# First iteration of the second attention with both units' products interleaved; feed-forward parts and the last head in another order

## The chip, the cores and the metric

One core of one Trainium2 chip runs the whole program. The metric is the device time of one execution in microseconds, the median of three.

## The reference

Two layers on x of shape (2, 1024, 512). Each adds an attention and a feed-forward part of the same normalized input.

```python
xn = _layernorm(x)
x = x + _L0_attn_ref(xn, ...) + _L0_ffn_ref(xn, ...)
xn = _layernorm(x)
x = x + _L1_attn_ref(xn, ...) + _L1_ffn_ref(xn, ...)

# layer 0 feed-forward: I = 1376
g, u = _qlinear(xn, gate...), _qlinear(xn, up...)      # int weights, scales, rank-32 term
out = _qlinear(silu(g) * u, down...)
# layer 1 feed-forward
h = relu(xn @ up_w) ** 2                               # 1024 wide
out = _layernorm(h @ down_w + moe_out @ fc2_w) * ln_gamma + ln_beta
# layer 1 attention: 32 heads of 128
q, k, v = silu(xn @ qkv_w.T)
for each block: scores = (q k^T) * decay; o = scores v + (q * q_decay) state
                state = state * block_decay + (k * k_decay)^T v
out = (sigmoid(xn @ gate_w.T) * norm_w * rmsnorm(o)) @ out_w.T
```

## The kernel before

Matrix products run in three passes of 16-bit halves (hi in float16, lo in bfloat16). Layer 0 and the second feed-forward go through the 2048 tokens in four blocks of 512; the first block, and in places the last, is written out, the others are a loop. The second attention runs 64 iterations, one for each head and batch. An iteration projects in two units, UA (queries and keys) and UB (values and gates), each with seven products of half-size blocks whose partial results are copied out and added; it does the scores, states and attention of the iteration before, and the output products of the one before that. The four engines each run their own order and meet at semaphores. Iteration 0 has only projections, so one unit's seven products follow one another with the copies between them; after iteration 63 comes one with only the attention, and then the last outputs, the row factors, and the final scaling.

Of the kernel before, what the change touches and what calls it, by code (L numbers as in the profile page):

```python
# [13 lines left out]
ALU = mybir.AluOpType  # L14
# [4 lines left out]
P = 128  # L19
D = 512  # L20
# [229 lines left out]
def phase_layer0(nc, t, sem, sb, bank, x_sb, xnT_hi, xnT_lo, ident, region, w1, norm1, key_dram):  # L250
# [137 lines left out]
    with nc.Block() as block:  # L388
# [309 lines left out]
        def _(pe):  # L698
# [22 lines left out]
            def block_of_tokens(j):  # L721
# [7 lines left out]
                wait(pe, scaled_done, TPB * j)  # L729
                split_products(bank[XA][:], [p for k in range(KT) for p in passes(  # L730
                    Ah[:, k * P:(k + 1) * P], Al[:, k * P:(k + 1) * P], xh[k], xl[k])]).then_inc(xa_done, 1)
                for o in range(OT0):
                    rows = slice(o * P, (o + 1) * P)
                    if o < 2:
                        wait(pe, x_done, TPB * j)
# [119 lines left out]
class TokenSums:  # L855
# [23 lines left out]
    def make(self, pool, b, kk, tmp, turns, free, want):  # L879


        tt, step = self.nc.gpsimd.tensor_tensor, self.step
        early = [self.block(part, kk, b, False) for part in range(2)]
        late = [self.block(part, kk, b, True) for part in range(2)]
        early2 = [self.block(part, 2 + kk, b, False) for part in range(2)]
        late2 = [self.block(part, 2 + kk, b, True) for part in range(2)]
        f, g = tmp[:, 0, :], tmp[:, 1, :]

        def done(ins):
            ins.then_inc(step, 1)  # L890
            self.steps += 1
            hold(pool, step, self.steps, turns)

        def split(c, src):
            hi, lo = (self.sum[part][:, b, c, kk, :] for part in range(2)) if c is not None else early
            done(self.nc.gpsimd.tensor_copy(hi, src))
            done(tt(lo, src, hi, ALU.subtract))

        done(tt(f, early2[0], early[0], ALU.subtract))
        done(tt(g, early2[1], early[1], ALU.subtract))  # L900
        done(tt(f, f, g, ALU.add))
        split(2, f)
        done(tt(f, early[0], late[0], ALU.subtract))
        done(tt(g, early[1], late[1], ALU.subtract))
        done(tt(f, f, g, ALU.add))
        split(0, f)
        done(tt(g, early2[0], f, ALU.subtract))
        done(tt(g, g, early2[1], ALU.add))
        split(1, g)
        done(tt(f, late2[0], g, ALU.subtract))  # L910
        done(tt(f, f, late2[1], ALU.add))
        hold(pool, free, want, turns)
        split(None, f)
# [16 lines left out]
def phase_norm1_ffn1(nc, t, sem, sb, bank, x_sb, xnT_hi, xnT_lo, ident, w1, y_place, hw, norm, xsums, spill):  # L930
# [47 lines left out]
    def dve_tail_factors(dve, j):  # L978
# [5 lines left out]
        norm_factors(nc, dve, ystep, c + 2 * TPB, small, mv, TPB, ysd, j + 1)  # L984
# [17 lines left out]
    with nc.Block() as block:  # L1002
# [14 lines left out]
        def _(pool):  # L1017
# [5 lines left out]
            def block_of_tokens(j):  # L1023
                for o in range(OT1):
                    hold(pool, sq_done, OT1 * j + o + 1, pool_turns)
                    hold(pool, down_mm, TPB * j, pool_turns)
                    nc.gpsimd.tensor_scalar(h_hi[:, o, :], sq[:, o % 2, :], 1.0, 0.0, ALU.mult, ALU.add).then_inc(h_hi_done, 1)
                if j == 0:
                    pool.wait_ge(norm.xn_done, NT)
# [3 lines left out]
                if j == 2:  # L1033
                    pool.wait_ge(norm.lo_done, NT)
                xsums.make(pool, j // 2, j % 2, xsum_tmp, pool_turns, up_mm, OT1 * (j + 1))

            block_of_tokens(0)
            hw.sums(pool, UA, 0, pool_turns)
            block_of_tokens(1)
            hw.lo_part(pool, UA, 0, pool_turns)  # L1040
            block_of_tokens(2)
            hw.sums(pool, UB, 0, pool_turns)
            block_of_tokens(3)

        @block.scalar
        def _(act):
# [34 lines left out]
            with act.Fori(1, NBLK) as j:  # L1081
                act_tail_sqrt(act, j - 1)
                act_tail_rows(act, j - 1)
                block_of_tokens(j)

        @block.vector
        def _(dve):
# [23 lines left out]
            def block_of_tokens(j):  # L1111
# [22 lines left out]
            with dve.Fori(1, NBLK) as j:  # L1134
                dve_tail_factors(dve, j - 1)
                dve_tail_rows(dve, j - 1)
                block_of_tokens(j)

        @block.tensor
        def _(pe):  # L1140
# [6 lines left out]
            def block_of_tokens(j):  # L1147
# [59 lines left out]
    return x1_done, act_tail_sqrt, act_tail_rows, dve_tail_factors, dve_tail_rows, (ystep, YSTEPS * NBLK, yvar, ysd, NBLK)  # L1207


def phase_attn1(nc, t, sem, sb, bank, x_sb, xnT_hi, xnT_lo, region, y, hw, ffn1_tail, xsums, spill):  # L1210
# [36 lines left out]
    x1_done, act_tail_sqrt, act_tail_rows, dve_tail_factors, dve_tail_rows, row_norm = ffn1_tail  # L1247
# [34 lines left out]

    def prod(i, u, block):

        return 14 * i + 7 * u + ISSUED[u].index(block) + 1

    FIRST, MIDDLE, LAST = range(1, 4)

    def copies(i, u, n):
        return 6 * i + 3 * u + n  # L1290

    C11, C22, C12 = range(3)
    JOINED = (C11, C22, C12), (C22, C11, C12)

    def adds(i, u, n):
        return 6 * i + 3 * u + JOINED[u].index(n) + 1

# [27 lines left out]
    with nc.Block() as block:  # L1325
        @block.sync
        def _(sp):
# [36 lines left out]
            def odd(i, h, more=True):  # L1364
# [13 lines left out]
                turn_values(i, 1, 0)  # L1378
# [3 lines left out]
            load_decay(0)  # L1382
            sp.wait_ge(x1_done, NT)
            spill.store(sp, NBLK - 1)
            even(0, 0, after=False)
# [6 lines left out]
            turn_values(NIT - 1, 1, 1)  # L1392
            turn_keys(NIT - 1, 1)
# [10 lines left out]
        def _(pool):  # L1404
# [27 lines left out]
            def even(i, h, after=True):  # L1432
# [5 lines left out]
                hw.lo_part(pool, UB, h, pool_turns)  # L1438
# [57 lines left out]
        def _(act):  # L1496
            def copy_out(i, b, u, n, dst):

                act.wait_ge(prod_done, prod(i, u, (A11, S2, S3)[n - 1]))
                nc.scalar.activation(dst, bank[X_BANK[b][u]][:], ACT.Copy).then_inc(copy_done, 1)  # L1500
# [39 lines left out]
            def values(i, b, n):  # L1540
# [3 lines left out]
                else:  # L1544
                    act.wait_ge(prod_done, prod(i, UB, A22))
                    wait(act, v_lo_done, 2 * i)
                    src = bank[X_BANK[b][UB]][:]
# [7 lines left out]
            def scores_hi(a, n):  # L1555
                act.wait_ge(pm_done, 2 * a + n + 1)
                nc.scalar.activation(p_hi[:, half(n)], bank[SC_BANK][:], ACT.Copy).then_inc(p_hi_done, 1)
# [15 lines left out]
            def iteration(i, b, h, project=True, attend=True, after=True, before=True, more=True):  # L1573

                a, first = i - 1, project and not after
                if before:
                    squares(a - 1, 1)
                if project:
                    copy_out(i, b, UA, FIRST, q_f[:, half(1)])
                if first:  # L1580
                    act_tail_sqrt(act, NBLK - 1)
                if after:
                    values_hi(i - 1, 1)
                if before:
                    gated_hi(a - 1, 1)
                if project:
                    queries(i, b, 1)
                    copy_out(i, b, UA, MIDDLE, q_f[:, half(0)])
                    queries_hi(i, b, 1)
                    if b == 0 and after:  # L1590
                        hw.act_hi(act, UB, h)
                    wait(act, kd_lo_done, 2 * i - 1)
                    copy_out(i, b, UA, LAST, k_f[:, half(0)])
                if first:
                    act_tail_rows(act, NBLK - 1)
                if after:
                    gates(i - 1, 1 - b, 1)
                if attend:
                    scores_hi(a, 0)
                if project:  # L1600
                    scaled_queries_hi(i, b, 1)
                    keys(i, b, 0)
                    keys(i, b, 1)
                    keys_hi(i, b, 0)
                if after:
                    gates(i - 1, 1 - b, 0)
                if project:
# [507 lines left out]
```

## Time and profile before

| | |
|---|---|
| time, median of three | 2466.7 us (2466.36 to 2468.99) |
| the profiled execution | 2463.39 us |
| its span | 2461.2 us |
| TensorE busy | 2357.1 us (96%) |
| VectorE busy | 1783.3 us (72%) |
| ScalarE busy | 1446.7 us (59%) |
| GpSimd busy | 1521.0 us (62%) |
| granted TensorE clock, mean | 0.994 |

```profile
## 2 busy tenths in 40 slices
PE   7999989998899999999999999999999999999995
DVE  8677654444677777777777777777777777777777
ACT  6345422223566666666666666666666666666663
POOL 3344335555766666777666667667777666667664
```

The span is cut into 40 equal slices of 61.5 us, and each digit is the busy share of one in tenths. Layer 0 is roughly the first six slices, the second feed-forward the next four, and the second attention begins near 596 us. PE is TensorE, DVE VectorE, ACT ScalarE, POOL GpSimd.

### The profile page before, as it was taken

The numbers are of one execution on the slowest core, as the hardware profiler recorded it, in microseconds if no ns is written. First come the engines' busy times: TensorE is split into PE (matmuls) and PEld (weight loads), VectorE is DVE, ScalarE is ACT, GpSimd is POOL, SyncE is SP. The second block draws the span as 40 slices with busy tenths as digits, with TensorE's granted clock in tenths as the row PEclk, the third lists the DMA queues.
The fourth block names the chain that finished last, engine by engine and source line by source line (L and its number), as shares of the span: only waits on it lengthen the run. The fifth ranks groups of instructions, "written<-read, shape, count | busy, mean of one in ns | idle before, by whom it ended". The sixth has DMA issues, their size and how long they took to land.

```text
span 2461.2 us, 49712 instructions
## 1 busy us (share of the span) xinstructions
PE 2357.1 (96%) x15265; PEld 1262.0 (51%) x15564; DVE 1783.3 (72%) x3023; ACT 1446.7 (59%) x2480; POOL 1521.0 (62%) x1311
## 2 busy tenths in 40 slices
PE   7999989998899999999999999999999999999995
PEld 3544444443455555555555555555555555555553
DVE  8677654444677777777777777777777777777777
ACT  6345422223566666666666666666666666666663
POOL 3344335555766666777666667667777666667664
PEclk9999999999999999999999999999999999999998
DMA  8001010100322222222222222222222222222233
GB/s 263 16 23 30 26 26 1 43 17 3 84 61 65 63 65 59 59 70 69 65 63 67 59 63 64 63 63 59 65 67 67 65 67 61 59 64 63 67 85 120
DMA packets 347492, 151.17 MB, mean 61 GB/s; under 512 B 296096, under 2 KB 317600, under 8 KB 346944
## 3 DMA queue, kind: packets, MB, share of 16 engines
q1 hardware_dynamic: 345344, 146.52, 24.2%
q10 hardware_dynamic: 2112, 4.19, 0.5%
q8 instruction: 19, 0.31, 0.1%
q14 instruction: 17, 0.14, 0.0%
HBM read 75.13 MB, written 8.40 MB: 34 GB/s over the span
## 4 chain that ended last, share of the span: by engine, by line
PE 72%; DVE 2%; issue 1%; ACT 1%; POOL 0%; SPq 0%; DMA 0%; DVEq 0%
PE bank L1881 46%; PE bank L1873 26%; POOL y_sum L1476 0%; DVE y_sum L1760 0%; DVE y_sum L991 0%; DVE y_sum L1866 0%; DVE y_small L160 0%; ACT y_sum L975 0%; DMA kT_lo<-region 0%; SPq L1338 0%; POOL v_lo L1424 0%; DVE x_sb L1737 0%; ACT w_hi L834 0%; PE bank L2034 0%; ACT region L1500 0%
## 5 line engine op out<-in xcount | busy, mean ns | idle before, releaser
L1760 DVE TENSOR_TENSOR y_sum<-bank,y_sum 128x512 f32<-128x512 f32 x512 | 343.7, 682 | 93.1 <-PE bank L1873 93.1
L1881 PE MATMUL bank<-xnT_hi,w_hi 128*128 128x512 f16 x1024 | 388.1, 379 | 8.3 <-ACT region L1525 3.6
L1881 PE MATMUL bank<-xnT_hi,w_lo 128*128 128x512 f16 x1024 | 388.1, 379 | 6.6
L1873 PE MATMUL bank<-ow_hi,x_sb 128*128 128x512 f16 x1024 | 387.4, 379 | 5.1 <-DVE x_sb L1754 1.7
L1407 POOL TENSOR_TENSOR region<-region 128x512 bf16<-128x512 f32 x128 | 161.9, 1265 | 370.8 <-ACT region L1529 370.8
L1881 PE MATMUL bank<-xnT_lo,w_hi 128*128 128x512 bf16 x898 | 340.3, 379 | 0.0
L1881 PE MATMUL bank<-xsum_hi,w_hi 128*128 128x512 f16 x768 | 292.6, 381 | 5.7 <-ACT region L1500 5.0
L1881 PE MATMUL bank<-xsum_hi,w_lo 128*128 128x512 f16 x768 | 292.1, 380 | 5.0
L838 POOL TENSOR_TENSOR w_lo<-w_stage,w_hi 128x1792 bf16<-128x1792 f32 x64 | 229.8, 3591 | 78.2 <-ACT w_hi L834 78.1
L1881 PE MATMUL bank<-xsum_lo,w_hi 128*128 128x512 bf16 x673 | 256.4, 381 | 0.0
L1500 ACT ACTIVATE region<-bank 128x512 f32<-128x512 f32 x256 | 152.7, 597 | 153.4 <-PE bank L1881 151.3
L1424 POOL TENSOR_TENSOR v_lo<-region,v_hi 128x512 bf16<-128x512 f32 x128 | 148.2, 1158 | 71.2 <-ACT v_hi L1553 71.2
L1430 POOL TENSOR_TENSOR x_sb<-x_sb,region 128x512 f32<-128x512 f32 x128 | 162.3, 1268 | 39.5 <-ACT region L1567 39.5
L1873 PE MATMUL bank<-ow_lo,x_sb 128*128 128x512 bf16 x479 | 181.5, 379 | 0.0
L1414 POOL TENSOR_TENSOR region<-region,k_decay 128x512 f32<-128x512 f32 x128 | 163.4, 1276 | 22.3 <-POOL region L1407 16.1
L1567 ACT ACTIVATE region<-bank 128x512 f32<-128x512 f32 x128 | 76.4, 597 | 151.5 <-PE bank L1873 147.7
L1881 PEld LDWEIGHTS bank<-xnT_hi,w_lo 128*128 128x128 bf16 x1024 | 100.2, 98 | 120.8
L1873 PE MATMUL bank<-x_sb 128*128 128x128 f16 (+1 forms) x1536 | 158.8, 219 | 1.7 <-DVE y_sum L1760 1.5
L1873 PEld LDWEIGHTS bank<-ow_hi,x_sb 128*128 128x128 f16 (+1 forms) x1024 | 100.3, 98 | 111.2 <-DVE y_sum L1760 4.1
L1500 ACT ACTIVATE gate<-bank 128x512 f32<-128x512 f32 x128 | 76.4, 597 | 135.5 <-PE bank L1881 131.4
L1881 PEld LDWEIGHTS bank<-xnT_hi,w_hi 128*128 128x128 f16 x1024 | 100.2, 98 | 108.7 <-issue 3.6
L1693 DVE TENSOR_TENSOR region<-bank,region 128x512 f32<-128x512 f32 x128 | 88.1, 689 | 93.0 <-PE bank L1881 78.2
(258 smaller groups left out, 5837.8 us busy)
## 6 DMA issues: line engine op xcount, KB each, us to landing
w_stage<-proj_w_dram SPq DMA_DIRECT2D x128, 256.0 KB, 2.8
ow_stage<-out_w_dram SPq DMA_DIRECT2D x32, 256.5 KB, 2.7
w_stage<-w_dram SPq DMA_DIRECT2D x24, 224.0 KB, 2.5
x_spill<-x_sb SPq DMA_DIRECT2D x4, 1024.0 KB, 4.4
x_sb<-x_dram SPq DMA_DIRECT2D x3, 1024.0 KB, 11.3
region<-gate_q_dram SPq DMA_DIRECT2D x5, 512.0 KB, 10.0
region<-up_q_dram SPq DMA_DIRECT2D x5, 512.0 KB, 9.3
region<-down_q_dram SPq DMA_DIRECT2D x5, 512.0 KB, 4.6
```

The source lines that it names most:

```text
L838: self.nc.gpsimd.tensor_tensor(self.lo[:, u], self.stage[:], self.hi[:, u], ALU.subtract).then_inc(self.done[u], 1)
L1407: nc.gpsimd.tensor_tensor(k_lo[:, b, half(n)], k_f[:, half(n)], k_hi[:, b, half(n)], ALU.subtract).then_inc(k_lo_done, 1)
L1414: nc.gpsimd.tensor_tensor(chunks4(k_f[:, half(n)]), chunks4(k_f[:, half(n)]), k_decay[:].unsqueeze(1).broadcast_to([P, CPH, CH]), ALU.mult ...
L1424: nc.gpsimd.tensor_tensor(v_lo[:, half(n)], v_f[:, half(n)], v_hi[:, half(n)], ALU.subtract).then_inc(v_lo_done, 1)
L1430: nc.gpsimd.tensor_tensor(ssum[:, cols], ssum[:, cols], sq, ALU.add).then_inc(ss_done, 1)
L1500: nc.scalar.activation(dst, bank[X_BANK[b][u]][:], ACT.Copy).then_inc(copy_done, 1)
L1567: nc.scalar.activation(sq, bank[O_BANK[n]][:], ACT.Square).then_inc(sq_done, 1)
L1693: nc.vector.tensor_tensor(dst, src, joined, ALU.add).then_inc(add_done, 1)
L1760: nc.vector.tensor_tensor(yt, bank[C_BANK[n % 2]][:], yt, ALU.add).then_inc(y_done, 1)
L1873: mm = nc.tensor.matmul(out, w, a, start=start and n == 0, stop=stop and n == len(pairs) - 1)
L1881: mm = nc.tensor.matmul(out[:], w, a, start=n == 0 and not onto, stop=n == len(pairs) - 1, skip_group_check=onto)
```

## The change

In layer 0's down projection the rank products and the main product of the first tile run over all but the last two tiles of h first, and then over those two; the low-rank product of each tile is issued one tile later. In the second feed-forward the down product waits for each tile of h_lo on its own; the normalization rows of the former block move behind the up products; GpSimd does the last block's beta additions and first sums ahead of its h_hi conversions; the second unit's first weights are split earlier. Iteration 0 of the second attention interleaves the products of both units, UB in the spare banks 5, 7 and 6, with new orders on ScalarE and VectorE; iteration 1 waits for other events; clearing y moves from GpSimd to VectorE. The last attention-only iteration is written out in another order on all engines. The loop over the heads keeps its order.

```diff
-                for o in range(OT0):
-                    wait(pe, h_lo_done, upto(j, o))
-                    A = slice(GU_COLS + o * R3, GU_COLS + (o + 1) * R3)
-                    for n, (w, a) in enumerate(passes(Ah[:, A], Al[:, A], h_hi[:, o, :], h_lo[:, o, :])):
-                        mm = nc.tensor.matmul(bank[HA][0:R3, :], w, a, start=(o == 0 and n == 0),
-                                              stop=(o == OT0 - 1 and n == 2))
-                mm.then_inc(xa_done, 1)
-                for i in range(TPB):
+                def down_rank(os):
+                    for o in os:
+                        wait(pe, h_lo_done, upto(j, o))
+                        A = slice(GU_COLS + o * R3, GU_COLS + (o + 1) * R3)
+                        for n, (w, a) in enumerate(passes(Ah[:, A], Al[:, A], h_hi[:, o, :], h_lo[:, o, :])):
+                            mm = nc.tensor.matmul(bank[HA][0:R3, :], w, a, start=(o == 0 and n == 0),
+                                                  stop=(o == OT0 - 1 and n == 2))
+                    if o == OT0 - 1:
+                        mm.then_inc(xa_done, 1)
+
+                def down_main(i, os):
                     ts = slice(i * P, (i + 1) * P)
-                    if i < 2:
-                        wait(pe, gs_done, upto(j, OT0 - 1))
-                    else:
-                        wait(pe, scaled_done, TPB * j + i - 1)
-                    split_products(bank[OUT_MAIN[i % 2]][:], [(a[:, o, ts], w0["down"][:, o, :]) for o in range(OT0)
-                                                              for a in (h_hi, h_lo)]).then_inc(dm_done, 1)
+                    if os[0] == 0:
+                        if i < 2:
+                            wait(pe, gs_done, upto(j, OT0 - 1))
+                        else:
+                            wait(pe, scaled_done, TPB * j + i - 1)
+                    for o in os:
+                        for n, a in enumerate((h_hi, h_lo)):
+                            mm = nc.tensor.matmul(bank[OUT_MAIN[i % 2]][:], a[:, o, ts], w0["down"][:, o, :],
+                                                  start=(o == 0 and n == 0), stop=(o == OT0 - 1 and n == 1))
+                    if os[-1] == OT0 - 1:
+                        mm.then_inc(dm_done, 1)
+
+                def down_low(i):
+                    ts = slice(i * P, (i + 1) * P)
                     wait(pe, stack_done, 3 * j + 3)
                     if i >= 2:
                         wait(pe, xl_done, TPB * j + i - 1)
                     nc.tensor.matmul(bank[OUT_LOW[i % 2]][:], stack[2][:, ts], w0["B"][0:R3, 2 * INT0P:],
                                      start=True, stop=True).then_inc(dl_done, 1)
+
+                down_rank(range(OT0 - 2))
+                down_main(0, range(OT0 - 2))
+                down_rank(range(OT0 - 2, OT0))
+                down_main(0, range(OT0 - 2, OT0))
+                for i in range(1, TPB):
+                    down_main(i, range(OT0))
+                    down_low(i - 1)
+                down_low(TPB - 1)
...
+            inner_hi(0)
+            add_beta(0)
+            sum_tokens(0)
             hw.sums(pool, UA, 0, pool_turns)
-            block_of_tokens(1)
+            inner_hi(1)
+            add_beta(1)
+            sum_tokens(1)
             hw.lo_part(pool, UA, 0, pool_turns)
-            block_of_tokens(2)
+            inner_hi(2)
+            add_beta(2)
+            pool.wait_ge(norm.lo_done, NT)
+            sum_tokens(2)
             hw.sums(pool, UB, 0, pool_turns)
-            block_of_tokens(3)
+            add_beta(3)
+            xsums.make_early(pool, 1, 1, xsum_tmp, pool_turns)
+            inner_hi(3)
+            xsums.make_late(pool, 1, 1, xsum_tmp, pool_turns, up_mm, OT1 * 3)
+            hw.lo_part(pool, UB, 0, pool_turns)
...
                 hi_part(j, lat_hi, lat_mm, LAT_BANK, lat_hi_done, exp_mm, LT1)
+                if not (isinstance(j, int) and j == 0):
+                    act_tail_rows(act, j - 1)
...
+            act.wait_ge(fc2_mm, TPB * NBLK)
+            hw.act_hi(act, UB, 0)
...
                     n = TPB * j + i + 1
+                    if not (isinstance(j, int) and j == 0):
+                        dve_tail_rows(dve, j - 1, range(i, i + 1))
                     wait(dve, down_mm, n)
                     wait(dve, routed_done, n)
-                    wait(dve, x1_done, TPB * j)
+                    if not (isinstance(j, int) and j == 0):
+                        dve.wait_ge(x1_done, n - TPB)
...
             with dve.Fori(1, NBLK) as j:
+                dve_tail_moments(dve, j - 1)
                 dve_tail_factors(dve, j - 1)
-                dve_tail_rows(dve, j - 1)
                 block_of_tokens(j)
...
-                    if i == 0:
-                        wait(pe, h_lo_done, OT1 * (j + 1))
                     wait(pe, y_done, TPB * j + max(i - 1, 0))
-                    products(bank[DOWN_BANK[i % 2]][:], [p for o in range(OT1) for p in passes(
-                        h_hi[:, o, ts], h_lo[:, o, ts], *w1_tile(W1_DOWN, o, D, 0, D))]).then_inc(down_mm, 1)
+                    for o in range(OT1):
+                        if i == 0:
+                            wait(pe, h_lo_done, OT1 * j + o + 1)
+                        for n, (w, a) in enumerate(passes(h_hi[:, o, ts], h_lo[:, o, ts], *w1_tile(W1_DOWN, o, D, 0, D))):
+                            mm = nc.tensor.matmul(bank[DOWN_BANK[i % 2]][:], w, a, start=(o == 0 and n == 0),
+                                                  stop=(o == OT1 - 1 and n == 2))
+                    mm.then_inc(down_mm, 1)
...
+    SPARE_X, SPARE_Y, SPARE_Z, LAST_SC = 5, 7, 6, 1
...
+    ISSUED_FIRST = ((UA, A11), (UA, A12), (UA, S2), (UB, A11), (UA, S3), (UB, A12), (UA, S1), (UB, S2), (UA, A22), (UA, S4),
+                    (UB, S3), (UB, S1), (UB, A22), (UB, S4))
...
+        return (SPARE_X, SPARE_Y, SPARE_Z) if at_start(i) and u == UB else (X_BANK[b][u], Y_BANK[b][u], Z_BANK[b][u])
...
             load_decay(0)
+            even(0, 0, after=False)
             sp.wait_ge(x1_done, NT)
             spill.store(sp, NBLK - 1)
...
-            pool.wait_ge(x1_done, NT)
-            for b in range(2):
-                nc.gpsimd.memset(y[:, b * NTB:(b + 1) * NTB, :], 0.0).then_inc(y_done, 1)
...
+            copy_out(0, 0, UA, FIRST, q_f[:, half(1)])
+            act_tail_sqrt(act, NBLK - 1)
+            copy_out(0, 0, UA, MIDDLE, q_f[:, half(0)])
+            queries(0, 0, 1)
+            queries_hi(0, 0, 1)
+            copy_out(0, 0, UA, LAST, k_f[:, half(0)])
+            copy_out(0, 0, UB, FIRST, gate[:, 0, half(1)])
+            act_tail_rows(act, NBLK - 1)
+            scaled_queries_hi(0, 0, 1)
+            copy_out(0, 0, UB, MIDDLE, gate[:, 0, half(0)])
+            keys(0, 0, 0)
+            keys(0, 0, 1)
+            keys_hi(0, 0, 0)
+            queries(0, 0, 0)
+            copy_out(0, 0, UB, LAST, v_f[:, half(0)])
+            queries_hi(0, 0, 0)
+            keys_hi(0, 0, 1)
+            decayed_keys_hi(0, 0)
+            scaled_queries_hi(0, 0, 0)
+            values(0, 0, 0)
+            decayed_keys_hi(0, 1)
+            values(0, 0, 1)
+            values_hi(0, 0)
...
+            values_hi(a, 1)
+            squares(a - 1, 1)
+            gated_hi(a - 1, 1)
+            scores_hi(a, 0)
+            gates(a, 1, 1)
+            scores_hi(a, 1)
+            gates(a, 1, 0)
             act.wait_ge(prod_done, 14 * NIT)
             x1_load(1)
-            iteration(NIT, 0, None, project=False)
+            states_hi(a, 0)
+            states_hi(a, 1)
+            for n in range(2):
+                squares(a, n)
+                gated_hi(a, n)
...
+            def clear_y(b):
+                nc.vector.memset(y[:, b * NTB:(b + 1) * NTB, :], 0.0).then_inc(y_done, 1)
...
+                    clear_y(0)
...
+            dve_tail_moments(dve, NBLK - 1)
+            sum_up(0, 0, UA, C11, q_f[:, half(1)])
             dve_tail_factors(dve, NBLK - 1)
-            iteration(0, 0, 0, attend=False, before=False)
+            queries_lo(0, 0, 1)
+            scaled_queries(0, 0, 1, 0)
+            sum_up(0, 0, UB, C11, gate[:, 0, half(1)])
+            sum_up(0, 0, UA, C22, k_f[:, half(0)])
+            scaled_queries_lo(0, 0, 1)
+            dve_tail_rows(dve, NBLK - 1, range(1))
+            sum_up(0, 0, UA, C12, q_f[:, half(0)])
+            dve_tail_rows(dve, NBLK - 1, range(1, 2))
+            queries_lo(0, 0, 0)
+            scaled_queries(0, 0, 0, 0)
+            sum_up(0, 0, UB, C22, v_f[:, half(0)])
+            scaled_queries_lo(0, 0, 0)
+            sum_up(0, 0, UB, C12, gate[:, 0, half(0)])
+            dve_tail_rows(dve, NBLK - 1, range(2, TPB))
...
+            gated_lo(a - 1, 0)
+            gated(a - 1, 0, 1)
+            mask_scores(a, 0, HEADS - 1)
+            add_out(a - 1, 0, 0)
+            gated_lo(a - 1, 1)
+            scores_lo(a, 0)
+            mask_scores(a, 1, HEADS - 1)
+            add_out(a - 1, 0, 1)
+            scores_lo(a, 1)
+            for n in range(2, 5):
+                add_out(a - 1, 0, n)
+            states(a, 0)
+            add_out(a - 1, 0, 5)
+            states_lo(a, 0)
+            states(a, 1)
+            add_out(a - 1, 0, 6)
+            states_lo(a, 1)
+            add_out(a - 1, 0, 7)
+            gated(a, 1, 0)
+            gated_lo(a, 0)
+            gated(a, 1, 1)
+            gated_lo(a, 1)
             rms_variance(0)
-            for n in range(NOUT):
-                add_out(NIT - 1, 1, n)
-                if n == 1:
-                    rms_factors(0)
-                if n == 5:
-                    rms_variance(1)
+            add_out(a, 1, 0)
+            rms_factors(0)
+            for n in range(1, 4):
+                add_out(a, 1, n)
+            rms_variance(1)
+            add_out(a, 1, 4)
             rms_factors(1)
+            for n in range(5, NOUT):
+                add_out(a, 1, n)
...
+                        pe.wait_ge(qd_lo_done, 2)
...
+            product_1(0, 0, UA, 0)
+            product_2(0, 0, UA)
+            product_6(0, 0, UA)
+            product_1(0, 0, UB, 0)
+            product_7(0, 0, UA)
+            product_2(0, 0, UB)
+            product_5(0, 0, UA)
+            product_6(0, 0, UB)
+            product_4(0, 0, UA)
+            product_3(0, 0, UA)
+            product_7(0, 0, UB)
+            product_5(0, 0, UB)
+            product_4(0, 0, UB)
+            product_3(0, 0, UB)
...
+            a, head = NIT - 1, HEADS - 1
+            output(a - 1, 0, head)
+            scores(a, 1, 0)
+            scores(a, 1, 1)
+            for n in range(1, 6):
+                output(a - 1, n, head)
+            update(a, 1, 0)
+            output(a - 1, 6, head)
+            output(a - 1, 7, head)
+            update(a, 1, 1)
+            attention(a, 1, 0)
+            pe.wait_ge(y_done, Y0 + NOUT * a)
+            attention(a, 1, 1)
             sum_squares(0)
-            for n in range(4):
-                output(NIT - 1, n, HEADS - 1)
+            for n in range(3):
+                output(a, n, head)
```

## Rows read from the trace of the kernel before

**Rows 1.** Waits of PE, whole span: waited for: us in total, times, longest us.

```profile
PE bank L769 <- DVE h_lo L656: 7.0, 3, 2.5
...
PE bank L1144 <- DVE h_lo L1108: 5.3, 4, 1.3
...
PE bank L1144 <- DVE y_sum L1104: 3.8, 2, 2.3
```

**Rows 2.** Waits of PE from 590 to 660 us, the start of the second attention.

```profile
PE bank L1881 <- ACT region L1500: 6.1, 4, 3.9
PE bank L1881 <- ACT region L1525: 3.6, 2, 2.7
...
PE bank L1881 <- DVE region L1693: 1.8, 1, 1.8
```

**Rows 3.** Windows in the tail: stretch, us, PE busy (count), PEclk, DMA, GB/s.

```profile
2400.00:2420.00 20.00, 16.46 (x132) 1.00 0.41 127
2420.00:2440.00 20.00, 14.68 (x136) 1.00 0.16 32
```

More of the change, by code:

```diff
@@ L728, in block_of_tokens @@
                     pe.wait_ge(chunk_done, A_READY)
-                wait(pe, scaled_done, TPB * j)
+                wait(pe, scaled_done, TPB * j - 1 if not first else 0)
                 split_products(bank[XA][:], [p for k in range(KT) for p in passes(
@@ L877, in operands @@
         return [(self.sum[0][:, b, product - 4, kk, :], self.sum[1][:, b, product - 4, kk, :]) for kk in range(2)]
[L879 to L886, printed above, removed]
-        f, g = tmp[:, 0, :], tmp[:, 1, :]
[L889 to L911, printed above, removed]
@@ new lines, in done, with split, sums_of, make_early @@
+    def done(self, pool, ins, turns):
+        ins.then_inc(self.step, 1)
+        self.steps += 1
+        hold(pool, self.step, self.steps, turns)
+    def split(self, pool, dst, src, turns):
+        self.done(pool, self.nc.gpsimd.tensor_copy(dst[0], src), turns)
+        self.done(pool, self.nc.gpsimd.tensor_tensor(dst[1], src, dst[0], ALU.subtract), turns)
+    def sums_of(self, b, c, kk):
+        return [self.sum[part][:, b, c, kk, :] for part in range(2)]
+    def make_early(self, pool, b, kk, tmp, turns):
+        tt = self.nc.gpsimd.tensor_tensor
+        early, early2 = ([self.block(part, k, b, False) for part in range(2)] for k in (kk, 2 + kk))
+        f, g = tmp[:, 0, :], tmp[:, 1, :]
+        self.done(pool, tt(f, early2[0], early[0], ALU.subtract), turns)
+        self.done(pool, tt(g, early2[1], early[1], ALU.subtract), turns)
+        self.done(pool, tt(f, f, g, ALU.add), turns)
+        self.split(pool, self.sums_of(b, 2, kk), f, turns)
@@ new lines, in make_late @@
+    def make_late(self, pool, b, kk, tmp, turns, free, want):
+        tt = self.nc.gpsimd.tensor_tensor
+        early, early2 = ([self.block(part, k, b, False) for part in range(2)] for k in (kk, 2 + kk))
+        late, late2 = ([self.block(part, k, b, True) for part in range(2)] for k in (kk, 2 + kk))
+        f, g = tmp[:, 0, :], tmp[:, 1, :]
+        self.done(pool, tt(f, early[0], late[0], ALU.subtract), turns)
+        self.done(pool, tt(g, early[1], late[1], ALU.subtract), turns)
+        self.done(pool, tt(f, f, g, ALU.add), turns)
+        self.split(pool, self.sums_of(b, 0, kk), f, turns)
+        self.done(pool, tt(g, early2[0], f, ALU.subtract), turns)
+        self.done(pool, tt(g, g, early2[1], ALU.add), turns)
+        self.split(pool, self.sums_of(b, 1, kk), g, turns)
+        self.done(pool, tt(f, late2[0], g, ALU.subtract), turns)
+        self.done(pool, tt(f, f, late2[1], ALU.add), turns)
@@ L912, in make @@
         hold(pool, free, want, turns)
-        split(None, f)
+        self.split(pool, early, f, turns)
 class Spill:
@@ L1571, in gated_hi, with iteration @@
                 nc.scalar.activation(g_hi[:, half(n)], bank[O_BANK[n]][:], ACT.Copy).then_inc(g_hi_done, 1)
-            def iteration(i, b, h, project=True, attend=True, after=True, before=True, more=True):
-                a, first = i - 1, project and not after
+            def iteration(i, b, h, before=True, more=True):
+                a = i - 1
                 if before:
                     squares(a - 1, 1)
[L1578 to L1583, printed above, removed]
+                copy_out(i, b, UA, FIRST, q_f[:, half(1)])
+                values_hi(i - 1, 1)
@@ L1584, in iteration @@
                 if before:
                     gated_hi(a - 1, 1)
[L1586 to L1607, printed above, removed]
-                    if b == 1 and more:
-                        act.wait_ge(prod_done, prod(i, UA, S4))
-                        hw.act_hi(act, UA, h + 1)
-                    wait(act, g_done, 2 * i - 2)
-                    copy_out(i, b, UB, FIRST, gate[:, b, half(1)])
-                    queries(i, b, 0)
-                    queries_hi(i, b, 0)
@@ L1627, in iteration @@
-                if attend:
-                    states_hi(a, 1)
-                if project and b == 1:
+                queries(i, b, 1)
+                copy_out(i, b, UA, MIDDLE, q_f[:, half(0)])
+                queries_hi(i, b, 1)
+                if b == 0:
+                    hw.act_hi(act, UB, h)
+                wait(act, kd_lo_done, 2 * i - 1)
+                copy_out(i, b, UA, LAST, k_f[:, half(0)])
+                gates(i - 1, 1 - b, 1)
+                scores_hi(a, 0)
+                scaled_queries_hi(i, b, 1)
@@ new lines, in iteration @@
+                keys(i, b, 0)
+                keys(i, b, 1)
+                keys_hi(i, b, 0)
+                gates(i - 1, 1 - b, 0)
+                if b == 1 and more:
+                    act.wait_ge(prod_done, prod(i, UA, S4))
+                    hw.act_hi(act, UA, h + 1)
+                wait(act, g_done, 2 * i - 2)
+                copy_out(i, b, UB, FIRST, gate[:, b, half(1)])
+                queries(i, b, 0)
+                queries_hi(i, b, 0)
+                if after_start(i):
+                    act.wait_ge(spill.last_done, 16)
@@ L1760, in add_out, with iteration @@
                 nc.vector.tensor_tensor(yt, bank[C_BANK[n % 2]][:], yt, ALU.add).then_inc(y_done, 1)
-            def iteration(i, b, h, project=True, attend=True, before=True):
+            def clear_y(b):
+                nc.vector.memset(y[:, b * NTB:(b + 1) * NTB, :], 0.0).then_inc(y_done, 1)
+            def iteration(i, b, h, before=True):
                 a, o, ab = i - 1, i - 2, 1 - b
-                first = project and not attend
-                attend_head = h if b else (h - 1 if h is not None else HEADS - 1)
+                attend_head = h if b else h - 1
                 if before:
@@ L1787, in iteration @@
                     add_out(o, b, 3)
[L1788 to L1794 removed]
+                scores_lo(a, 0)
+                scaled_queries_lo(i, b, 1)
+                sum_up(i, b, UA, C12, q_f[:, half(0)])
                 if before:
@@ L1895, in product_2 @@
+                product(bank[banks(i, b, u)[0]], u, b, A11).then_inc(prod_done, 1)
             def product_2(i, b, u):
-                if u == UA:
-                    wait(pe, add_done, adds(i - 1, UB, C12))
-                else:
+                if u == UB and not at_start(i):
                     pe.wait_ge(qd_lo_done, 2 * i + 2)
-                product(bank[Y_BANK[b][u]], u, b, A12).then_inc(prod_done, 1)
+                elif u == UA and not at_start(i) and not after_start(i):
+                    pe.wait_ge(add_done, adds(i - 1, UB, C12))
@@ L2029, in sum_squares @@
+                product_4(i, b, UB)
+                product_2(i, b, UB)
+                product_3(i, b, UB)
+                attention(a, ab, 1)
             def sum_squares(b):
```

296 lines of the change are left out of this document (143 added, 153 removed).

## The prediction

> TensorE bounds this kernel: it is busy for 2357.1 of 2461.2 us, and the loop over the heads has nothing to give. The change removes no matrix work, so it can only shrink TensorE's idle time, about 104 us in all, at the few places it touches.
>
> The feed-forward parts. TensorE waits 7.0 us for the last h_lo halves ahead of the first down projection (three times), 5.3 us for the same thing in the second feed-forward (four times), and 3.8 us because VectorE, busy with the former block's normalization, is late with the first relu [rows 1]. The change lets the products of the tiles that are already there run ahead of the late ones (18 matmuls, 3.9 us at the 0.216 us from one start to the next, against waits of at most 2.5 us), and moves the normalization rows behind the up products. I expect 14 of these 16.1 us back.
>
> The start of the second attention. The three largest waits there are 6.1, 3.6 and 1.8 us, 11.5 us together: TensorE waits for copies and activations of one unit's chain of seven products [rows 2]. With the second unit's products between them most of these waits are filled, but iteration 1 must now wait for the last scaled queries, a chain of some seven VectorE and ScalarE steps of 0.6 to 0.7 us, and clearing y moves to VectorE. I count 8 us.
>
> The tail. Between 2400 and 2440 us TensorE idles for 3.5 + 5.3 = 8.9 us [rows 3]. The reordering fills part of it, but what follows, sums into y, factors and the final scaling, is a VectorE queue that stays as long. I count 4 us.
>
> The sum is 14 + 8 + 4 = 26 us: 2466.7 - 26 is about 2441 us.
>
> The strongest way to the other side: GpSimd's beta additions and early sums, some 10.7 us, now stand ahead of the last block's h_hi conversions and stall the up products, while the clearing of y holds VectorE ahead of the states, so that both give back more than the waits yield, and the time is about 2474 us.
>
> I predict 2441 us, between 2431 and 2454 us, with chances of 0.94 for faster, 0.04 for the same and 0.02 for slower.

## The result and the profile after

The changed kernel takes 2446.85 us (median of 4, 2442.66 to 2449.13) against 2466.53 us: 19.7 us less, ratio 0.9916 with a 95% interval of 0.9899 to 0.9934. The forecast was 2441 us, between 2431 and 2454 us.

The profiled executions are only 14.3 us apart (2463.39 and 2449.13 us): that of before was quick for its kernel (mean granted clock 0.994), and that of after is the slowest of its four (0.991). So the stages below add up to 14.2 us and not to 19.7 us.

The head of the page after:

```profile
span 2447.0 us, 49726 instructions
## 1 busy us (share of the span) xinstructions
PE 2359.8 (96%) x15265; PEld 1265.2 (52%) x15564; DVE 1803.5 (74%) x3025; ACT 1446.1 (59%) x2480; POOL 1528.1 (62%) x1309
```

The number of matmuls (15265) is that of before, so the difference is idle time and clock. Both traces show 15564 weight loads, one for each matmul in the traces that are complete, so 299 matmul records are missing in each; busy times are compared here only between traces with the same count. The waits of TensorE after, over the whole span (waited for: us in total, times, longest):

```profile
PE bank L2004 <- DVE y_sum L1870: 9.1, 5, 5.0
PE bank L1194 <- PEq L388: 8.6, 1, 8.6
PE bank L701 <- DVE s L685: 4.1, 3, 1.4
```

The first line belongs to the tail, where TensorE waits for VectorE's sums into y; it was 3.0 us before. All three waits of [rows 1] are gone: no h_lo wait is left in either feed-forward, and none for the relu. But the wait at the hand-over from layer 0 (the line of PEq L388) was 4.1 us before and is 8.6 us now, and the one at the start of layer 0's blocks (s L685) went from 2.0 to 4.1 us. At the start of the second attention, 585 to 660 us, where [rows 2] had 11.5 us:

```profile
PE bank L2004 <- issue: 2.7, 1, 2.7
PE bank L2004 <- DVE x_sb L1834: 2.6, 1, 2.6
PE bank L2012 <- ACT region L1599: 2.5, 1, 2.5
PE bank L2012 <- DVE region L1803: 1.9, 1, 1.9
```

The last of them, 1.9 us, is at 604.16 us, ahead of the last of iteration 0's 14 products, and is the only stall left in that iteration, which had 8.3 us of stalls before; it is the wait of 1.8 us in [rows 2], so that one stayed. The first three come in iteration 1, which had 6.3 us of stalls before and has 7.8 us now.

The tail after, in windows like those of [rows 3] (stretch, us, PE busy, PEld, DVE, ACT, POOL, PEclk, DMA, GB/s):

```profile
2415.00:2420.00 5.00, 4.58 (x23) 2.70 (x25) 3.85 (x14) 2.93 (x5) 1.26 (x1) 0.79 0.00 0
2420.00:2425.00 5.00, 5.00 (x20) 3.51 (x20) 1.28 (x4) 0.12 (x1) 1.26 (x1) 0.50 0.00 0
2425.00:2430.00 5.00, 3.08 (x8) 0.81 (x6) 4.53 (x9) 4.50 (x8) 3.79 (x4) 0.69 0.00 0
```

The granted clock falls to half, 1.2 GHz, in the middle of the last outputs and stays there from 2417.9 to 2428.1 us. Before, every window of this part up to 2442 us shows 1.00.

Cut at fixed instructions, the two traces give the stages. The marks are the starts of the first matmul of the second feed-forward, the first projection, the first output product, the last projection and the first sum of squares, and the end of the span.

| stage, us | before | after | difference |
|---|---|---|---|
| up to the second feed-forward | 350.1 | 349.6 | -0.5 |
| second feed-forward | 245.8 | 235.6 | -10.2 |
| attention, up to the first output product | 63.3 | 57.4 | -5.9 |
| the heads, up to the last projection | 1752.6 | 1752.6 | 0.0 |
| up to the sums of squares | 21.1 | 19.2 | -2.0 |
| to the end | 28.2 | 32.5 | +4.3 |

The second feed-forward is the largest piece. Of layer 0's expected gain almost nothing arrived, and the tail lost time. TensorE in the second and third stage, before (stretch, us, PE busy, PEclk, DMA, GB/s):

```profile
350.14:595.97 245.83, 231.92 (x1192) 0.99 0.06 21
595.97:659.28 63.31, 48.42 (x265) 0.95 0.28 67
```

And after:

```profile
349.63:585.25 235.62, 230.50 (x1192) 0.99 0.06 22
585.25:642.67 57.42, 47.44 (x265) 0.94 0.33 73
```

In the feed-forward the idle time fell from 13.9 to 5.1 us, in the start of the attention from 14.9 to 10.0 us.

Two of the waits left in iteration 1, 2.6 and 2.7 us, end right after VectorE has caught up with work that stood in its queue behind the clearing of y. VectorE there:

```profile
618.50 3.47 DVE L1873 MEMSET y_sum<- 128x4096 f32 x1 [0.80 <-issue]
...
623.18 0.68 DVE L1834 TENSOR_TENSOR x_sb<-bank,x_sb 128x512 bf16<-128x512 f32 x1
...
627.84 3.47 DVE L1873 MEMSET y_sum<- 128x4096 f32 x1 [0.80 <-issue]
631.23 0.63 DVE L1853 TENSOR_TENSOR x_sb<-x_sb 128x512 bf16<-128x512 f32 x1
```

And TensorE:

```profile
624.01 0.83 PE L2004 MATMUL bank<-region 128*128 128x128 f16 x12 [2.56 <-DVE x_sb L1834]
631.96 0.49 PE L2004 MATMUL bank<-x_sb 128*128 128x128 f16 x6 [2.73 <-issue]
```

L1834 makes the low halves of the scores and L1853 those of the states; TensorE goes on 0.15 and 0.10 us after they end. Before, GpSimd cleared y, and neither wait is there. No run moves the clearing alone, so what it costs is read from the trace and not shown by a run.

### The profile page after: what moved, and what is told of

Read it like the earlier page. It is cut to its first block, busy times and chain, and to the rows that moved or that the text cites. A ratio compares the mean times of both kernels' runs of the same rounds, so it can differ in the third digit from the quotient of the medians.

```text
span 2447.0 us, 49726 instructions
## 1 busy us (share of the span) xinstructions
PE 2359.8 (96%) x15265; PEld 1265.2 (52%) x15564; DVE 1803.5 (74%) x3025; ACT 1446.1 (59%) x2480; POOL 1528.1 (62%) x1309
## 4 chain that ended last, share of the span: by engine, by line
PE 73%; DVE 2%; issue 1%; ACT 0%; DVEq 0%
PE bank L2012 46%; PE bank L2004 26%; DVE y_sum L1870 0%; DVE y_sum L1997 0%; DVE y_sum L1021 0%; DVE y_sum L1873 0%; PE bank L2160 0%; DVE x_sb L1847 0%; DVE x_sb L1024 0%; ACT y_sum L1003 0%; DVE x_sb L1864 0%; DVE x_sb L1834 0%; ACT region L1599 0%; DVE bank L1803 0%; DVE region L1803 0%
## 5 line engine op out<-in xcount | busy, mean ns | idle before, releaser
L1515 POOL TENSOR_TENSOR region<-region,k_decay 128x512 f32<-128x512 f32 x128 | 163.4, 1277 | 22.3 <-POOL region L1508 16.1
```

Source lines behind the costliest of these rows:

```text
L1515: nc.gpsimd.tensor_tensor(chunks4(k_f[:, half(n)]), chunks4(k_f[:, half(n)]), k_decay[:].unsqueeze(1).broadcast_to([P, CPH, CH]), ALU.mult ...
```

## What held layer 0's end, in the two traces

TensorE's last matmul of layer 0 starts at 345.67 us before and at 340.69 us after, 5.0 us earlier, and yet the next stage starts only 0.5 us earlier. The timeline of VectorE and GpSimd at that end, before (start us, us, engine line op, operands, idle before and its releaser):

```profile
340.90 0.69 DVE L685 TENSOR_TENSOR s<-bank,w_down_scale 128x512 f32<-128x512 f32 x1 [2.96 <-PE bank L701]
341.50 0.68 DVE L688 SCALAR_TENSOR_TENSOR x_sb<-bank,x_sb 128x512 f32 x1
342.22 0.69 DVE L691 TENSOR_TENSOR x_sb<-x_sb,s 128x512 f32 x1
342.83 1.21 DVE L676 TENSOR_REDUCE att<-prob 128x64 f32<-128x1024 f32 x1
...
345.25 4.53 POOL L490 TENSOR_TENSOR x_sb<-x_sb,att 128x512 f32 x4 [8.54 <-DVE att L681]
```

After:

```profile
337.37 0.68 DVE L685 TENSOR_TENSOR s<-bank,w_down_scale 128x512 f32<-128x512 f32 x1
341.00 0.69 DVE L688 SCALAR_TENSOR_TENSOR x_sb<-bank,x_sb 128x512 f32 x1 [2.94 <-PE bank L796]
...
342.33 1.21 DVE L676 TENSOR_REDUCE att<-prob 128x64 f32<-128x1024 f32 x1
...
344.76 4.51 POOL L490 TENSOR_TENSOR x_sb<-x_sb,att 128x512 f32 x4 [8.54 <-DVE att L681]
```

GpSimd's addition of the attention to x ends the layer. It waits for VectorE's sums (att), which stand in VectorE's queue behind the third tile's low-rank part (L688). The change issues that low-rank product one tile later, so VectorE scales the tile at 337.37 us and then waits 2.94 us for L796.

## The experiments

The gain in this table is against the kernel before, measured beside it on the same chip; "feed-forward" and "start" are the second and third stage of the table above, "squares" and "end" its last two.

| kernel | median us | gain us | ratio and interval | feed-forward starts | feed-forward | start | squares | end |
|---|---|---|---|---|---|---|---|---|
| changed | 2446.85 | 19.7 | 0.9916 (0.9899 to 0.9934) | 349.6 | 235.6 | 57.4 | 19.2 | 32.5 |
| low_with_tile | 2439.23 | 26.7 | 0.9893 (0.9877 to 0.9910) | 341.0 | 237.8 | 56.2 | 19.1 | 28.8 |
| ffn2_before | 2463.32 | 2.6 | 0.9993 (0.9983 to 1.0002) | 350.2 | 254.9 | 56.1 | 19.1 | 32.5 |
| start_before | 2450.60 | 15.3 | 0.9938 (0.9922 to 0.9955) | 349.6 | 235.6 | 61.8 | 19.1 | 28.8 |
| tail_before | 2447.90 | 18.0 | 0.9924 (0.9908 to 0.9941) | 350.0 | 237.5 | 56.0 | 21.9 | 28.2 |
| only_down_wait | 2462.72 | 3.8 | 0.9987 (0.9977 to 0.9997) | 350.3 | 242.9 | 62.1 | 21.8 | 28.2 |
| only_wait_rows | 2459.16 | 7.4 | 0.9971 (0.9960 to 0.9983) | 351.1 | 240.7 | 62.0 | 21.2 | 29.4 |

The heads take 1752.6 us in every one of them. The stages come from one profiled execution each, and differ by some 2 us between kernels with the same code there: the changed feed-forward takes 235.6 us twice at a mean granted clock of 0.99, and 237.5 and 237.8 us at 0.98; the changed start takes 57.4 us at 0.94, and 56.0 to 56.2 us at 0.97.

### low_with_tile: layer 0's low-rank products with their own tiles

```diff
-                for i in range(1, TPB):
-                    down_main(i, range(OT0))
-                    down_low(i - 1)
-                down_low(TPB - 1)
+                down_main(1, range(OT0))
+                down_low(0)
+                down_low(1)
+                for i in range(2, TPB):
+                    down_main(i, range(OT0))
+                    down_low(i)
```

> The changed kernel, with layer 0's low-rank product of a tile of 128 tokens issued right behind that tile's main product again (that of the first tile behind the second's). Theory: the changed kernel ends TensorE's work of layer 0 5.2 us earlier, but the second feed-forward starts only 0.5 us earlier, since VectorE's last attention sums stand in its queue behind the third tile's low-rank product, which now comes one tile (4.75 us) later, and GpSimd's 4.5 us addition to x follows them. Then the second feed-forward's first matmul moves from 349.6 us to about 345.5 us and the time falls by about 4 us, to 2443 us. Rival: the end of layer 0 is set by the tail of the attention whatever this order is, because its exponentials and sums are late by themselves: then the first matmul stays within 1 us of 349.6 us and the time at 2447 us.

The feed-forward starts at 341.0 us, 8.7 us earlier, twice what was expected, and the gain grows from 19.7 to 26.7 us. VectorE's attention sum and GpSimd's addition in this run:

```profile
333.68 1.21 DVE L676 TENSOR_REDUCE att<-prob 128x64 f32<-128x1024 f32 x1
...
336.10 4.51 POOL L490 TENSOR_TENSOR x_sb<-x_sb,att 128x512 f32 x4 [4.81 <-DVE att L681]
```

The waits of TensorE from 75 to 352 us in it, all there are:

```profile
PE bank L1196 <- PEq L388: 4.8, 1, 4.8
PE bank L234 <- ACT prob L226: 2.4, 3, 0.8
```

The other half of the 8.7 us is the wait at the block starts, s L685, 4.1 us after the change, which is gone as well: TensorE's last matmul now starts at 335.75 us, 4.9 us earlier. (The 5.2 us of the expectation are counted to the last two matmuls.) The theory holds, and it had left out that the late low-rank product also delays the bank for the next block.

### ffn2_before: the down wait and the normalization rows put back in the changed kernel

```diff
-                        if i == 0:
-                            wait(pe, h_lo_done, OT1 * j + o + 1)
+                        if i == 0 and o == 0:
+                            wait(pe, h_lo_done, OT1 * (j + 1))
...
             with dve.Fori(1, NBLK) as j:
                 dve_tail_moments(dve, j - 1)
                 dve_tail_factors(dve, j - 1)
+                dve_tail_rows(dve, j - 1)
                 block_of_tokens(j)
```

(and the rows of ScalarE likewise)

> The changed kernel with two parts of the second feed-forward put back: the down product waits for all eight tiles of h_lo at once, and the normalization rows of the former block come ahead of the up products. Theory: these two parts are the main cause of the gain, worth the 5.3 and 3.8 us of TensorE's waits they were aimed at: the stretch from the first matmul of this feed-forward to the first of the second attention grows from 235.6 us back to about 245 us, and the time to about 2456 us. Rival: GpSimd's new order and the earlier splitting of the second unit's weights carry half of it: then the stretch grows by 5 us or less.

The stage takes 254.9 us, 9 us more than even before the change, and all but 2.6 us of the gain is gone; the interval (0.9983 to 1.0002) doesn't exclude that all of it is. The profiled execution took 2467.25 us, 3.9 us more than the median. Neither theory expected more than the 9.1 us. The waits of TensorE show where it comes from:

```profile
PE bank L1191 <- DVE y_sum L1150: 9.5, 2, 7.3
...
PE bank L1243 <- DVE h_lo L1154: 5.2, 4, 1.3
```

The 5.2 us is the down wait, back as before. The relu wait is 9.5 us instead of 3.8 us, 7.3 us of it in the last block, where GpSimd now adds beta while VectorE does the factors:

```profile
539.16 4.93 POOL L1064 TENSOR_TENSOR x_sb<-x_sb,y_sum 128x512 f32<-128x512 f32 x4
539.26 1.19 DVE L162 TENSOR_TENSOR y_small<-y_small 128x4 f32<-128x4 f32 x1
540.48 1.20 DVE L164 TENSOR_SCALAR y_small<-y_small 128x4 f32<-128x4 f32 x1
...
547.24 1.75 DVE L1021 TENSOR_TENSOR y_sum<-y_sum 128x512 f32<-128x512 f32 x1
```

In the kernel before, with GpSimd free there, the same operations are:

```profile
537.18 0.16 DVE L162 TENSOR_TENSOR y_small<-y_small 128x4 f32<-128x4 f32 x1
537.38 0.17 DVE L164 TENSOR_SCALAR y_small<-y_small 128x4 f32<-128x4 f32 x1
...
540.27 0.68 DVE L991 TENSOR_TENSOR y_sum<-y_sum 128x512 f32<-128x512 f32 x1
```

The two waits make 14.7 of the 19.2 us by which the stage is longer than in the changed kernel. The granted clock in it is lower too, 0.97 against 0.99. So this run is no clean measure of the two parts: it adds a collision that neither kernel has. That called for the two runs below, which start from the kernel before.

### only_down_wait and only_wait_rows: the parts alone, in the kernel before

The first has the per-tile wait of the diff above alone; the second also moves the rows on ScalarE and VectorE behind the up products, with GpSimd as before.

> The kernel before with one thing of the change alone: in the second feed-forward the first down product waits for each tile of h_lo on its own. Theory (the waits of TensorE here are paid in full): the four waits of 1.3 us, 5.3 us together, go away, the stretch from the first matmul of this feed-forward to the first of the attention falls from 245.8 to about 240.5 us, and the time by about 5 us. Rival (the gain came from GpSimd's new order, which goes with the down wait): the stretch falls by less than 2 us.

> The kernel before with the down wait for each tile on its own, and the normalization rows of the former block moved behind the up products on ScalarE and VectorE; GpSimd's order and all else as before. Theory: these two carry the whole gain of the second feed-forward, so the stretch falls to about 236 us, as in the changed kernel (235.6 us), and the time by 9 to 10 us against the kernel before; that the changed kernel without these two took 254.8 us is then the cost of GpSimd's new order when it meets the former place of the rows. Rival: GpSimd's new order is needed for a part of it: then the stretch stays at 239 us or more.

The down wait alone gains 3.8 us, and its stage falls by 2.9 us (idle time from 13.9 to 9.8 us, TensorE busy 1.1 us longer, with a clock of 0.98 instead of 0.99). The four waits ahead of the down products, 5.3 us, are gone as the theory said; but the relu wait grew from 3.8 to 4.6 us and the one at the stage's end from 1.8 to 2.2 us, so they aren't paid in full. The rival's mark, less than 2 us, is passed. Both together gain 7.4 us, and the stage takes 240.7 us: 5.1 us less than before, but above the theory's 236 us and above the rival's mark of 239 us. What is left is at the stage's end. TensorE waits there in this run

```profile
PE bank L1887 <- PEq L1002: 5.1, 1, 5.1
```

for the block to end, where GpSimd is still at the token sums:

```profile
586.96 1.16 POOL L910 TENSOR_TENSOR y_sum<-xnT_hi,y_sum 128x512 f32<-128x512 f16 x1
...
590.10 1.15 POOL L897 TENSOR_TENSOR xnT_lo<-y_sum,xnT_hi 128x512 bf16<-128x512 f32 x1
```

In the changed kernel this wait is 1.8 us, and GpSimd has ended 5 us before it. So GpSimd's new order is worth 3.3 us, once the other two parts have made TensorE faster: the rival is right in this. The rest of the 5.1 us to the changed kernel is TensorE's busy time, 232.3 against 230.5 us at a clock of 0.98 against 0.99, and is no part of the change: against the two kernels with the changed feed-forward at 0.98, 237.5 and 237.8 us, the difference is 2.9 to 3.2 us. GpSimd's order alone was not run.

### start_before: the start of the attention put back

Products, waits and orders of iterations 0 and 1 as before, the spill and the second unit's weights at their former places, and y cleared on GpSimd; among them

```diff
-            product_1(0, 0, UB, 0)
-            product_7(0, 0, UA)
-            product_2(0, 0, UB)
+            product_7(0, 0, UA)
+            product_5(0, 0, UA)
...
-                    clear_y(0)
+            for b in range(2):
+                nc.gpsimd.memset(y[:, b * NTB:(b + 1) * NTB, :], 0.0).then_inc(y_done, 1)
```

> The changed kernel with the start of the second attention put back: one unit's products after the other's, the waits of iterations 0 and 1, the spill and the second unit's weights at their former places, y cleared on GpSimd. Theory: interleaving is worth the 5.9 us that the two traces show between the first matmul of the attention and the first output product (63.3 against 57.4 us): this stretch becomes about 63 us and the time about 2453 us. Rival: part of the 5.9 us comes from the feed-forward ahead of it (weights and normalization ready earlier): then the stretch grows by 3 us or less.

The stage is 61.8 us and the gain 4.4 us smaller than the changed kernel's; the feed-forward ahead is untouched at 235.6 us. The waits of [rows 2] are back (5.6, 3.6 and 1.6 us). The stage grew by 4.4 us, above the rival's mark of 3 us but short of the 5.9 us that the theory named, and the time is 2450.6 us and not 2453 us. So interleaving, with what was put back beside it, is worth 4 to 6 us. The intervals of the two ratios overlap by 0.0012; it is the stage that shows it, with 61.8 us against 56.0 to 57.4 us in the four traces with the new start.

### tail_before: the last iteration and the last sums in their former order

```diff
-            scores(a, 1, 0)
-            scores(a, 1, 1)
-            for n in range(1, 6):
-                output(a - 1, n, head)
-            update(a, 1, 0)
+            scores(a, 1, 0)
+            output(a - 1, 1, head)
+            output(a - 1, 2, head)
+            update(a, 1, 0)
...
-            for n in range(3):
+            for n in range(4):
                 output(a, n, head)
             sum_squares(1)
```

> The changed kernel with the last attention-only iteration, the last outputs and the sums of squares in their former order on all engines. Theory: the new order shortens the part up to the sums of squares by 2 us (20.7 to 18.8 us from the last projection matmul), but what follows took 32.6 us against 28.2 us, since TensorE's granted clock stood at half from 2419 to 2429 us there and VectorE waited for TensorE; if the new order brings that clock, the former order takes it away and the tail is 49 us from the last projection to the end, against 51.3 us, and the time is 1 to 3 us shorter. Rival: the half clock comes and goes by itself, and the new order is worth its 2 us: then the time is 2 us longer when both hold the full clock.

The former order takes 21.9 + 28.2 = 50.1 us from the last projection, and the new one at full clock 19.1 + 28.8 = 47.9 us (start_before and low_with_tile). But the former order wasn't at full clock in this trace (stretch, us, PE busy, PEclk, DMA, GB/s):

```profile
2396.13:2418.07 21.94, 14.14 (x140) 0.92 0.47 132
```

In the kernel before the same part shows 1.00 and takes 21.1 us, the whole tail 49.3 us. So at full clock the new order is worth 1.4 us. The medians, 1.7 us of gain apart with overlapping intervals, don't settle it. Of the four traces with the new order in the tail, two (changed and ffn2_before) show 32.5 us to the end, with the half clock for some 10 us, and two show 28.8 us without it. The half clock thus costs 3.7 us here, and it isn't there in each execution. The former order has it too: three of its four traces (tail_before, only_down_wait, only_wait_rows) show it for 3.4 us, and their tails take 50.0 to 50.6 us. So the rival is nearer: the former order doesn't keep the half clock away, and at full clock it is the slower one. Whether the new order makes the long stretch more likely stays open.

## Why the prediction was right, and where it was wrong

The forecast was 26 us less, 2441 us; measured were 19.7 us less, 2446.85 us against 2466.53 us. Bounding the kernel by TensorE's idle time was right: the matmuls are the same, the loop over the heads takes 1752.6 us in both traces, and in these two traces all that was gained was gained ahead of it. The three terms of the sum all came in too high: 10.7 us in the feed-forwards instead of 14, 5.9 instead of 8 at the start of the attention, and a loss of 2.4 us in the tail instead of a gain of 4. The range, 13 us to the slower side, took that in.

**The main cause is the second feed-forward.** Its stage fell from 245.8 to 235.6 us, 10.2 of the 14.2 us by which the two profiled spans differ. TensorE's idle time in it went from 13.9 to 5.1 us; the rest, 1.4 us, is busy time, and as much as that comes and goes with the clock (kernels with the same code in this stage took 235.6 to 237.8 us). The forecast named two waits there, 5.3 us ahead of the down products and 3.8 us for the relu, 9.1 us together, and both are gone: the first down product now waits for each tile on its own, and the normalization rows of the former block stand behind the up products. With these two parts alone in the former kernel the time was 2459.2 us, 7.4 us less than its 2466.5 us; with the down wait alone it was 2462.7 us. What the forecast had not seen is that GpSimd would end the stage once TensorE was faster: with those two parts alone TensorE waited 5.1 us at the end of the stage, against 1.8 us in the changed kernel, where GpSimd does the last block's beta additions and first sums earlier. That this order brings the 3.3 us is read from the two traces; it was not run alone. The forecast had this new order only as a risk.

**The step that failed is layer 0.** The forecast counted TensorE's wait of 7.0 us ahead of the first down projection as nearly all gained, in its 14 of 16.1 us. The wait went away, but the layer ended only 0.5 us earlier. The same edit issues the low-rank product of each tile one tile later. VectorE takes its queue in order, so its last attention sums stood behind the third tile's low-rank part (it began at 341.00 us although the tile had been scaled at 337.37 us), and GpSimd's 4.5 us addition to x, which ends the layer, stood behind them. The wait for a bank at the start of each block grew too, from 2.0 to 4.1 us in all. With the low-rank products issued with their own tiles again, and all else changed, the second feed-forward started at 341.0 instead of 349.6 us, and the kernel took 2439.2 us, 26.7 us less than before. That this is the 26 us of the forecast is luck in part, as the other terms missed too. The forecast asked only what TensorE waits for, and not what the end of the layer waits for.

The Trainium skill's page "Perfetto Trace Analysis", in its section on the TensorE instruction, says that ScalarE, VectorE and GpSimd are strict first-in, first-out queues. The trace agrees: VectorE's attention sum, whose input, the exponentials times the values, GpSimd had finished at 336.2 us, begins at 342.33 us, right behind the two operations on the third tile.

**The start of the attention was mis-sized.** Forecast were 8 us, the traces show 5.9 us (63.3 to 57.4 us), and with the whole start put back into the changed kernel the gain shrank by 4.4 us. The forecast took 6.1, 3.6 and 1.8 us as three waits that the second unit's products would fill; the first two are sums of four and of two stalls, some of them in iteration 1, where nothing was interleaved. Iteration 0 went as forecast: its stalls fell from 8.3 to 1.9 us, and what is left is the wait ahead of its last product, which was 1.8 us before. Iteration 1 did not: its stalls grew from 6.3 to 7.8 us. Those of 2.7 us for a copy and 2.4 us for the transposing DMA went away, but waits of 2.5, 2.6 and 2.7 us stand there now. The last two, 5.3 us together, end right behind VectorE's work on the scores and on the states, which had stood in its queue behind the two clearings of y, 3.47 us each. So the clearing of y, which the forecast named and allowed for, is the likely cause that it came out short, though no run moves it alone. The chain of the last scaled queries, which the forecast named as the new wait, ended in time: iteration 1's first product started at 605.47 us, right behind the one ahead of it.

**The tail gave nothing in the profiled execution.** Forecast were 4 us. The part up to the sums of squares became 2.0 us shorter, the rest 4.3 us longer (28.2 to 32.5 us), because the granted clock stood at half over some 10 us of the last outputs: the 16 small matmuls of the second sum of squares took 3.41 us instead of 1.84 us. In two other kernels with the same new order the clock stayed full, and this rest took 28.8 us. At full clock the new order takes 47.9 us from the last projection to the end, and the kernel before, at full clock there as well, 49.3 us: the term is 1.4 us, a third of what was forecast. With the former order put back into the changed kernel the tail took 50.1 us, with a clock of 0.92 in its first part.

The way to the slower side, GpSimd's earlier additions against the up products, did not happen as such: in the changed kernel VectorE waited 5.2 us for h_hi once and TensorE didn't stall. But it is real next to the former order of VectorE. With the normalization rows and the down wait put back and GpSimd's order kept, TensorE waited 7.3 us in one place, the stage took 254.9 us, and the kernel 2463.3 us. Its other half, the clearing of y that holds VectorE ahead of the states, did happen, at 5.3 us at most. The parts of this change aren't additive: GpSimd's new order is worth 3.3 us with the rows moved, and costs TensorE 5.7 us more of the relu wait (9.5 against 3.8 us) without it.

## What to carry to other kernels

A wait of the bounding engine is worth its length only if the stage ends with that engine; look at the last instruction ahead of the barrier on every engine, and at what stands in front of it in its own queue. When a product is issued later to hide one wait, go through the consumer's queue: everything behind its consumer moves too. And when one engine's work is moved, check which other engine's instructions it now runs beside, since an undo of one part alone can be worse than either whole.

## What the runs showed of the hardware that was not expected

- VectorE and GpSimd hold each other up per instruction. Factor operations on 128x4 elements take 0.16 to 0.17 us alone and 1.18 to 1.20 us while GpSimd adds tiles of 128x512, each of which takes about 1.23 us (0.68 us becomes up to 1.75 us for a 128x512 operation of VectorE, and 1.15 us becomes up to 1.58 us for a 128x512 addition of GpSimd beside one). A chain of small operations so costs one GpSimd operation for each link. The Trainium skill's page "SBUF — State Buffer", section "SBUF: two separate sides", says that the two engines share a port pair under a lock that is held for a whole instruction, and that VectorE takes it, among others, for an operation with two inputs in SBUF. The trace agrees, with 1.19 us for a link of the chain with two such inputs beside 4.93 us for four additions; the link with one tensor input took 1.20 us as well.
- The granted clock halves for a few microseconds at a time even while TensorE is busy. In the second feed-forward of the changed kernel (stretch, us, PE busy, PEclk, DMA, GB/s):

```profile
472.00:476.00 4.00, 3.81 (x55) 0.96 0.00 0
476.00:477.00 1.00, 1.00 (x3) 0.50 0.00 0
477.00:480.00 3.00, 3.00 (x11) 0.65 0.95 322
480.00:484.00 4.00, 4.00 (x20) 1.00 0.36 152
```

  Just before it TensorE had done the routing products, 128x8 elements each. Such stretches fall behind some of the four routings and not behind others, and not behind the same ones in each run. They go with the spread of the times: the second feed-forward with the same code took 235.6 us at 0.99 and 237.8 us at 0.98, and the four executions of the changed kernel have spans of 2440.5 us at a mean clock of 0.993 and 2447.0 us at 0.991.
